# A fused decoder layer: ScalarE's activation tables loaded directly instead of by a spare activation

### What does this kernel compute?

```python
# x: (4, 1024, 256) f32, ctx: (4, 77, 256) f32
def attn(x):                       # self-attention, one head, sigmoid weights
    q, k, v = x @ Wq.T + bq, x @ Wk.T + bk, x @ Wv.T + bv
    s = layer_norm(q) @ layer_norm(k).T / sqrt(256)
    a = sigmoid(s - log(1024))
    return ((a @ v) @ Wo.T + bo) * layerscale

def xattn(x, ctx):                 # cross-attention, 16 heads of 16
    logits = heads(x @ wq.T + bq) @ heads(ctx @ wk.T + bk).T / sqrt(16)
    return merge(softmax(logits) @ heads(ctx @ wv.T + bv)) @ dense.T + bd

def ffn(x):                        # RWKV channel mixing
    xr, xk = mu_r*x + (1-mu_r)*prev(x), mu_k*x + (1-mu_k)*prev(x)
    return sigmoid(xr @ W_r.T) * (square(relu(xk @ W_k.T)) @ W_v.T)

x = layer_norm(x + attn(x))
x = layer_norm(x + xattn(x, ctx))
y = layer_norm(x + ffn(x))
```

### What was edited?

When the table has to be changed, `table_for` now issues the load itself. The spare column, the spare activations and their wait for the constants are gone. At the start the Identity activation on a spare column is replaced by `table_for(ACT.Sigmoid)`, with no wait in front; so the Sigmoid table is the first one, and `sigmoid(0)` finds it asked for already. With a load written by hand the build puts in no loads of its own. The order of all other calls is as before.

```diff
@@ def _(act)
-                loaded, spares = [None], count()
+                loaded = [None]
 
                 def table_for(func):
 
                     if loaded[0] != func:
                         loaded[0] = func
-                        w.wait_ge(*consts_pool.at(0))
-                        n = 8 * (next(spares) % NSPARE)
-                        act.activation(spare[:, n:n + 1], nlogs[:], func)
+                        act.preload_act_table(func)
...
                 act.dma_start(brow[:], io["brow"]).then_inc(load_b.sem, 16)
-                w.wait_ge(*consts_pool.at(0))
-                act.activation(spare[:, 8 * NSPARE - 1:], nlogs[:], ACT.Identity)
+                table_for(ACT.Sigmoid)
                 act.dma_start(columns[:], io["columns"]).then_inc(load_id.sem, 16)
                 first_x_hi(0)
```

More of the change, by code:

```diff
@@ L1 @@
 from contextlib import ExitStack
-from itertools import count
 import numpy as np
@@ L59 @@
 ND = 5
-NSPARE = 8
 class Done:
@@ L155, in decoder_layer @@
         consts = tensor(ctx, "consts", [P, 12])
-        nlogs, spare = tensor(ctx, "nlogs", [P, 1]), tensor(ctx, "spare", [P, 8 * NSPARE])
+        nlogs = tensor(ctx, "nlogs", [P, 1])
         bxd = tensor(ctx, "bxd", [P, D])
```

### Where does the old version spend its time?

The page is one execution under the profiler, slowest core; times in us unless marked ns, Lnnn a source line. Parts: engine busy times, 40 slices in busy tenths (PEclk is TensorE's granted clock), DMA queues, the critical chain, the costliest instruction groups (busy, mean ns, idle before and its releaser), DMA issues.

```text
span 531.8 us, 12709 instructions
## 1 busy us (share of the span) xinstructions
PE 515.0 (97%) x4530; PEld 468.3 (88%) x4530; DVE 443.7 (83%) x995; ACT 450.4 (85%) x1130; POOL 381.9 (72%) x554
## 2 busy tenths in 40 slices
PE   9999999999999999999999999999999898999994
PEld 6888999898989898989898989999898787899994
DVE  4787868878888879797979797778878888999996
ACT  3765579998989898989898989899999899898965
POOL 1774747676867676767667675767778889897996
PEclk9999999999999999999999999999999999999998
DMA  6410120110010110101010100020511000011122
GB/s 193 128 49 21 38 60 6 42 39 2 14 50 27 35 38 24 42 19 52 12 39 3 39 2 22 21 74 28 166 35 41 2 2 1 22 41 41 41 80 100
DMA packets 23269, 22.50 MB, mean 42 GB/s; under 512 B 1724, under 2 KB 23204, under 8 KB 23205
## 3 DMA queue, kind: packets, MB, share of 16 engines
q1 hardware_dynamic: 22770, 21.35, 12.7%
q10 hardware_dynamic: 434, 0.34, 0.2%
HBM read 14.55 MB, written 6.82 MB: 40 GB/s over the span
## 4 chain that ended last, share of the span: by engine, by line
PE 70%; ACT 12%; DVE 9%; issue 4%; POOL 4%; POOLq 0%; DVEq 0%; ACTq 0%
PE st L298 16%; PE acc L298 14%; PE xb L298 10%; PE proj L298 10%; PE xb L2077 5%; PE xb L2096 5%; ACT p_sb L594 4%; PE xb L2064 4%; DVE xm L1485 3%; ACT L545 2%; PE proj L1973 2%; PE xb L1885 1%; POOL rs L1110 1%; PE st L1893 1%; DVE kkT_lo L1299 1%
## 5 line engine op out<-in xcount | busy, mean ns | idle before, releaser
L594 ACT ACTIVATE p_sb<-xb,neg_mx 128x77 f32<-128x77 f32 x512 | 120.0, 366 | 5.2 <-DVE neg_mx L1412 4.9
L1047 POOL TENSOR_TENSOR fold<-p_sb 128x640 f32<-128x640 f32 x32 | 50.2, 1568 | 75.4 <-ACT p_sb L594 75.1
L1052 POOL TENSOR_TENSOR p_sb<-p_sb,rc 128x1280 f32<-128x1280 f32 x32 | 75.3, 2353 | 23.8 <-DVE rc L1425 23.7
L298 PE MATMUL acc<-vv_hi,aT_hi 128*128 128x256 f32 x256 | 76.6, 299 | 0.0
L545 ACT ACT_TABLE_LOAD x58 | 74.4, 1283 | 1.0
L298 PE MATMUL st<-qkT_hi 128*128 128x256 f32 x256 | 74.8, 292 | 0.0
L298 PE MATMUL st<-qkT_lo,qkT_hi 128*128 128x256 f32 x256 | 72.4, 283 | 0.0
L298 PE MATMUL st<-qkT_hi,qkT_lo 128*128 128x256 f32 x256 | 72.4, 283 | 0.0
L298 PE MATMUL acc<-vv_lo,aT_hi 128*128 128x256 f32 x256 | 72.2, 282 | 0.0
L298 PE MATMUL acc<-vv_hi,aT_lo 128*128 128x256 f32 x256 | 72.2, 282 | 0.0
L1412 DVE TENSOR_REDUCE neg_mx<-xb 128x4 f32<-128x308 f32 x128 | 53.7, 467 | 17.1 <-PE xb L2064 16.7
(11 more groups left out here) (262 smaller groups left out, 1707.9 us busy)
## 6 DMA issues: line engine op xcount, KB each, us to landing
xs<-in_x SPq DMA_DIRECT2D x16, 256.0 KB, 3.0
xraw<-in_xT SPq DMA_DIRECT2D x15, 256.0 KB, 2.9
out_y<-y SPq DMA_DIRECT2D x15, 256.0 KB, 2.1
x_kept<-xs SPq DMA_DIRECT2D x10, 256.0 KB, 2.2
x2s_a<-x_kept SPq DMA_DIRECT2D x2, 512.0 KB, 5.0
x2s_b<-x_kept SPq DMA_DIRECT2D x2, 512.0 KB, 7.1
x2s_c<-x_kept SPq DMA_DIRECT2D x1, 512.0 KB, 3.7
cT<-in_cT SPq DMA_DIRECT2D x1, 308.0 KB, 3.3
```

The source lines that it names most:

```text
L298: mm = pe.matmul(out, s_, m_, start=first and k == 0 and q == 0, stop=last and k == n - 1 and q == 2, skip_group_check=not check)
L594: ex = act.activation(weights(t)[:, h // KH * (H // 2) + KH * n + h % KH, 0:SC], logits[n][:, h * SC:(h + 1) * SC], ACT.Exp, bias=neg_mx[: ...
L1047: pool.tensor_tensor(fold[:].rearrange("p (h k) -> p h k", k=FO), p[:, :, 0:FO], p[:, :, FO:2 * FO], ALU.add).then_inc(fo_pool.sem, 1)
L1052: pool.tensor_tensor(weights(t), weights(t), rc[:, t % 2].rearrange("p (h o) -> p h o", o=1) .to_broadcast([P, H, SP]), ALU.mult).then_inc ...
```

### How long did it take before?

| | before |
|---|---|
| time, median of 3 | 535.03 us (534.8 to 535.73) |
| span of the profiled execution | 531.8 us |
| TensorE busy | 515.0 us, 97% |
| ScalarE busy | 450.4 us, 85% |
| VectorE busy | 443.7 us, 83% |
| GpSimd busy | 381.9 us, 72% |
| table loads at line 545 | 58, 1283 ns each, 31.0 to 414.5 us |
| spare activations at line 545 | 58, 203 ns each |
| table load at line 707 | 1, at 2.21 us |

### Did it help?

Change in run time: -0.27%.

| | before | after |
|---|---|---|
| time, median of 8 | 535.11 us (534.75 to 535.73) | 533.83 us (533.03 to 534.68) |
| ratio to before | | 0.9973 (0.9963 to 0.9983): 0.9 to 2.0 us less |
| span of the profiled execution | 531.8 us | 532.1 us |
| ScalarE busy | 450.4 us | 442.7 us |
| table loads | 59, the second at 31.0 us | 58, the second at 73.58 us |

The changed kernel is 1.3 us faster by the two medians (1.4 by the ratio), while its profiled execution is 0.3 us longer than that of before. The profile of before comes from an unusually quick execution: the timed ones lie 1.8 us above the span of their own record (533.92 us for the 532.1 of after), so a span of 531.8 would belong to a time of about 533.6, and none of the 23 timed executions of before on record was under 534.65. What follows rests therefore on distances inside the traces and on second profiles, not on the two spans.

The account below looks back on a forecast made before the run. TensorE bounds the middle, ScalarE stands on the chain in the first 90 us and from 350 to 416 us. First load 0.68 plus eight switches 0.88 is 1.56 us, taken as 1.4 off 535.03: 533.6 us, range 532.3 to 535.2.

Parts of the forecast that it names:

- Each switch: At each load the next real activation starts where the spare one did, 0.11 us earlier; 6.4 us of ScalarE in all.
- The first load: At 31.02 us the load before the first sigmoid falls away, 1.39 us earlier; counted as 0.68 us, VectorE's wait.
- Eight switches: Eight of nine loads on the chain save 0.11 us each, 0.88 us; some lost where TensorE is nearly full.
- The middle: From 205 to 231 us TensorE is busy all 26.00 us, ScalarE 23.96; time saved on ScalarE there is off the path.
- The rival: After 416 us engines interleave worse; one extra 1.5 us wait gives about 535.1, two 536.6; chance slower by over 0.2% 0.07.

### Why was the prediction right, and which of its terms were off?

**What made the time.** The main cause is the load that no longer stands in front of the first sigmoid, and beside it the 0.11 us saved at the switches on the path. With the first table alone changed the kernel took 534.56 us against 535.27, 0.7 us less; with the loads direct everywhere but the first sigmoid's load kept it took 534.77 us, 0.5 us less. Together 1.2 us; the whole change measured 1.3 us (535.11 to 533.83, the interval allows 0.9 to 2.0). Single executions of one kernel differ by as much, so it matters that the fastest ones moved in the same way: 534.65 us before, 533.71 with the first table alone, 534.03 with the direct loads alone, 533.03 with the whole change. The forecast was 1.4 us and 533.6. That it came so close is in part luck: it had the first load a little too small and the other switches clearly too large.

**Each switch is 0.11 us shorter, not 0.20: right.** The load keeps its 1.28 us, and the next real activation starts 1.30 us after the load's start instead of 1.41. ScalarE's busy time fell by 7.7 us, about 57 times 0.11 and one load. The Trainium skill, "ScalarE: Activation LUTs", section "What ACT_TABLE_LOAD costs", has back-to-back activations overlap by about 93 ns; the trace agrees, since a spare activation of 203 ns cost 110. The same section gives 1283 ns for a load, as measured here, and adds a drain of about 1380 ns to every switch; here the trace shows otherwise. In the kernel before an activation ends at 205.80 us, the load starts at 205.81, and 1.30 us later the next activation runs, so the measured switch counts.

**The first load was counted as 0.68 us, VectorE's wait, and not as the full 1.39: nearly right.** Between two turns of queries and keys on TensorE, at 31.7 and 47.3 us, both profiles of before took 15.56 us and both of the changed kernel 14.77 and 14.76. So it is worth 0.79 us. The rest of the 1.39 is lost because TensorE has become the chain: before, the chain there ran over the load, the sigmoid and VectorE's work up to 37.4 us, and in the changed kernel it is TensorE's work alone from 28 to 48 us. VectorE's wait of 0.68 us was a fair guess at it, no more.

**Eight switches of 0.11 us on the path, 0.88 us, of which 0.16 was taken off again for losses: mis-sized.** Three of the eight stand between the first and the third cross-attention scores, at 73, 79 and 82 us. They were counted at 0.33 and gave 0.20 (23.41 to 23.21 us). The five after 340 us were counted at 0.55. With the loads direct but the first one kept, the stretch from 340 to 440 us took 100.40 us against 100.51 and 100.64 in the two profiles of before, so 0.1 to 0.2 us; in the complete change it took 100.65 and 100.64, which is nothing. A load's share of the chain does not say that a shorter switch shortens it. In a second profile of the kernel before, only three of the five (those at 401, 411 and 416 us) were on the chain at all, and in the changed kernel none is: at 400, 411 and 414 us the chain runs over TensorE and VectorE instead. Another chain was nearly as long. One place shows how: where ScalarE came earlier, it then waited for VectorE's maximum of the scores. In the changed kernel the exponentials behind the load at 350.81 us started at 352.69, with 0.60 us idle for that maximum; before, they had started at 352.34, 0.08 us behind the spare activation. In both profiles of the changed kernel they started 0.84 to 0.85 us after VectorE's first maximum had started, but 0.57 us after it with the first load kept and 0.58 before. Why they do stays open.

**The middle, where TensorE sets the pace, gives nothing: right in its outcome, too simple in its reason.** The 245.0 us from the third to the 22nd group of scores are the same within 0.02 us in all profiles of both kernels. The reason given was that TensorE is busy for all 26 us while ScalarE has over 2 us to spare. Four spare activations at each of the 37 switches there, 0.39 us a switch, made the kernel 3.4 us slower (537.26 us) and the cycle of one pair of tiles 0.42 us longer. ScalarE still had 1.53 of its 2.36 us of idle time in a cycle, about 1.0 of it in one wait for TensorE in front of a sigmoid, so not all idle time can be used; and TensorE's busy share stayed at 100% all the same.

**The rival, a worse interleaving by 1.5 us or more: not what came.** Such swings exist, but they belong to single executions. At 55 us VectorE's product takes 0.69 or 1.65 us, depending on whether a transfer lets GpSimd start ahead of it, in all eight profiles; this moved the stretch from 47 to 71 us between 24.1 and 24.9 us in profiles of both kernels. The Trainium skill, "SBUF — State Buffer", section "Who interferes with whom", has a VectorE instruction with two inputs in SBUF contend with GpSimd's reads, and the order of issue decide who is blocked; the trace agrees, as the one that started second was the long one, 1.65 us on VectorE or 1.73 on GpSimd. The prediction had put the risk behind 416 us: after 440 us the kernels took between 91.4 and 92.3 us, with both values in before.

**What stays open.** The two stretches that repeat give 0.99 us (0.79 and 0.20). No stretch shows where the rest of the 1.3 comes from; the interval, from 0.9, allows that there is none. Whether the change also makes the good case at 55 us more frequent can't be told from two profiles of each kernel: one good and one bad for either.

### What carries over to other kernels?

Look for the load in front of the first use of a second table: where the functions of the start are in that table too, loading it first takes a whole load (here 1.28 us, of which 0.8 came through) off the beginning, where the shorter switches gave about 0.5 together. Loads on the chain of one profile are candidates, not a sum: here nine loads stood on it and the five late ones gave back at most 0.2 us together. Nor does added work price removed work: at three switches four spare activations cost 1.08 of their 1.17 us, and the shorter switch gave back 0.20 of 0.33. Price a removed instruction by the start of the next one, not by its own duration, and count it only where the engine that waits for it has nothing else that ends at the same time. When a change is worth a microsecond, compare distances between the same two instructions in several profiles: in three of seven stretches they repeated within 0.01 us here, where the spans differed by 2 us for the same code.

### What was not expected of the hardware?

- A profiled execution can be better than all timed ones, as far as their spans tell: the two profiles of the kernel before have spans of 531.8 and 533.8 us with the same instructions, 0.7 us of it from who came first at 55 us, 0.4 from the first 32 us and 1.0 from the end, less 0.1 between 340 and 440 us.
- TensorE shows as busy for 26.33 of 26.33 us with 242 matmul records and for 25.91 of 25.91 with 241. In such stretches its busy time can't tell whether another engine slows it; the distance between two marks can.
- Four activations of one column in a row take 0.48 us and delay the next by 0.39, about 0.1 us each: small activations overlap with their neighbours, but they are not free.
